# Four graph layers: residuals added by accumulating DMAs, and load and gather steps taken from when buffers are free

### What does this kernel compute?

```python
x = _layernorm(x + _L0_gnn_ref(x, src, dst, ...), axis=-1)   # h = relu(h @ W1 + b1) @ W2 + b2; batch norm
x = _layernorm(x + _L1_gnn_ref(x, edge_index, ...), axis=-1) # attention, layernorm, relu, attention
x = _layernorm(x + _L2_gnn_ref(x, edge_index, ...), axis=-1) # relu(attention + bias)
x = _layernorm(x + _L3_gnn_ref(x, edge_index, ...), axis=-1) # attention + bias
# attention: h = x @ W; alpha = softmax over a node's edges of leaky_relu(a_src[src] + a_dst[dst])
#            out = segment_sum(h[src] * alpha, dst)
```

### Which lines change?

The residual is no longer loaded into a buffer (`res`, `iso_r`) and added by VectorE. Instead VectorE finishes the sum, counts `summed`, and GpSimd issues a DMA that adds the residual from DRAM onto the sum in SBUF. This holds for round 0 of all 49 groups and rounds 2, 3 and 4 of the connected ones, 118 in all. In round 0 `bn_add` is added by VectorE where GpSimd added it to the residual before. VectorE's part is split: `value` at two steps behind, `spread` (the statistics) at three, and all later parts move back by one step. The two buffers of a lone group change places with each group (`value_of`, `kept_of`). The freed space gives `own` a sixth and `got` a seventh buffer. Loads and gathers get their step from when their buffer is free. The destination's part of the attention score (four columns) is stored in the row itself (264 columns, not 260) and comes back with it, where ScalarE copied it to a table `ED` before.

```diff
+def load_steps(units, lead, to_free, to_rows):
+    at, last = {}, {0: -lead}
+    for v in units:
+        if v and v.con:
+            last[v.t + 1] = v.s + to_rows
...
+    for v in units:
+        if v and (v.con or v.t == 0):
+            step = v.s - lead
+            if v.con:
+                step = max(step, last[v.t])
+                if v.before:
+                    step = max(step, v.before.s + to_free)
+            elif v.g >= 3:
+                step = max(step, taken[2, v.g - 3] + to_free)
...
+def gather_steps(units, lead, GOT, to_sum):
...
+        if n >= GOT:
+            steps[n] = max(steps[n], jobs[n - GOT][0].s + to_sum)
+        if n:
+            steps[n] = max(steps[n], steps[n - 1])
...
-        turn[b] = (t + 1, g, n + LAG) if t < 4 else (0, g + FLY, n + LAG + 3)
+        turn[b] = (t + 1, g, n + LAG) if t < 4 else (0, g + FLY, n + LAG)
...
-    RW = C + 4
-    MW = C + 8
+    RW = C + 8
...
-        OWN, GOT, RES, FLY, NORMS = 5, 6, 2, 3, 4
+        OWN, GOT, FLY, NORMS = 6, 7, 3, 4
...
-        TO_VALUE, TO_SCALE, TO_NORM, TO_PRODUCT, TO_TAKE = 2, 3, 4, 5, 6
-        LAG = TO_TAKE - TO_VALUE
+        TO_SUM, TO_SPREAD, TO_SCALE, TO_NORM, TO_PRODUCT, TO_TAKE = 2, 3, 4, 5, 6, 7
+        LAG = TO_TAKE - TO_SPREAD
...
-        gather_at = gather_steps(units, 3)
+        gather_at = gather_steps(units, 3, GOT, TO_SUM)
+        load_at = load_steps(units, 3, TO_PRODUCT, TO_PRODUCT)
...
+            def value_of(v):
+                return iso_buf[v.g // FLY % 2][v.g % FLY]
+            def kept_of(v):
+                return iso_buf[1 - v.g // FLY % 2][v.g % FLY]
...
-                        load(unit(s + 2))
+                        for v in load_at.get(s, []):
+                            load(v)
...
-                    def add_to_residual(v):
-                        if v is None or v.t != 0:
+                    def add_residual(v):
+                        if v is None or not (v.t == 0 or (v.con and v.t > 1)):
                             return
-                        at_least(e, "bn", 1)
+                        at_least(e, "summed", v.added + 1)
                         if v.con:
...
-                            done(tt(r[:], r[:], repeated(bn_add[:], NB), ALU.add), "res_more")
+                            if v.t == 0:
+                                x = xs_dram[:, R0 + v.g * NB:R0 + (v.g + 1) * NB, :]
+                            else:
+                                kept_landed(e, con[KEPT[v.t - 2], v.g])
+                                x = x_dram[v.t - 1][:, v.g * NB:(v.g + 1) * NB, :]
+                            landed(e.dma_start(own[v.b][:, :, 0:C], x, accum_op=ALU.add), f"con_moved{v.b}")
                         else:
...
-                            done(tt(r[:], r[:], repeated(bn_add[:], NB), ALU.add), "iso_more")
+                            landed(e.dma_start(value_of(v)[:], xs_dram[:, v.g * NB:(v.g + 1) * NB, :], accum_op=ALU.add),
+                                   f"iso_moved{v.g % FLY}")
...
                     for s in range(-3, steps + TO_TAKE + 1):
-                        add_to_residual(unit(s))
                         for v, k in gather_at.get(s, []):
                             gather(v, k)
+                        add_residual(unit(s - TO_SUM))
                         scatter(unit(s - TO_PRODUCT))
...
-                        ed = ED[:, v.g * NB:(v.g + 1) * NB, 0:H]
+                        ed = own[v.b][:, :, C + 4:C + 4 + H]
...
+                        if v.t == 0:
+                            if v.i < 2:
+                                at_least(e, "bn", 1)
+                            link(tt(o, o, repeated(bn_mul[:], NB), ALU.mult))
+                            done(tt(o, o, repeated(bn_add[:], NB), ALU.add), "summed")
+                        else:
+                            gathered(v)
+                            if v.t == 3:
+                                done(ts(o, o, 0.0, None, ALU.max), "summed")
+                            elif v.t > 1:
+                                e.sem_inc(sem("summed"), 1)
+
+                    def spread(v):
+                        if v is None:
+                            return
+                        if v.t == 0 or (v.con and v.t > 1):
+                            moved_here = v.moved - (128 if v.t == 4 else 0)
+                            at_least(e, f"con_moved{v.b}" if v.con else f"iso_moved{v.g % FLY}", moved_here)
...
                     for s in range(steps + TO_TAKE + 1):
                         take(unit(s - TO_TAKE))
-                        value(unit(s - TO_VALUE))
+                        value(unit(s - TO_SUM))
                         weigh(unit(s))
+                        spread(unit(s - TO_SPREAD))
                         shift(unit(s - TO_SCALE))
...
-                        e.activation(rows[v.k % 2][:, 2 * j:2 * j + 2, :], p[:, :, 0:RW], ACT.Copy)
-                        r = v.g * NB + 2 * j
-                        done(e.activation(ED[:, r:r + 2, :], p[:, :, RW:RW + 4], ACT.Copy), "rows")
+                        done(e.activation(rows[v.k % 2][:, 2 * j:2 * j + 2, :], p[:, :, 0:RW], ACT.Copy), "rows")
```

More of the change, by code:

```diff
@@ L32 @@
     g: int
+    s: int = 0
     i: int = 0
@@ L38 @@
     kept: int = 0
-    outs: int = 0
-    r: int = 0
+    moved: int = 0
+    added: int = 0
     w: int = 0
@@ L90, in schedule @@
         spaced.append(v)
-    i = k = r = w = job = pair = slot = row_pair = 0
+    i = k = added = w = job = pair = slot = row_pair = 0
     iso_slots = {True: 0, False: 0}
     holds = [None] * OWN
-    loads, kept, outs = [0] * OWN, [0] * OWN, [0] * OWN
-    for v in spaced:
+    loads, kept, moved = [0] * OWN, [0] * OWN, {}
+    for s, v in enumerate(spaced):
         if v is None:
             continue
-        v.i, v.pair, v.slot = i, pair, slot
+        v.s, v.i, v.pair, v.slot = s, i, pair, slot
         i += 1
@@ L108, in schedule @@
                 v.kept = kept[v.b]
[L109 to L114, removed]
             if v.t > 0:
@@ L127, in schedule @@
                 slot += 2
+        if v.t == 0 or (v.con and v.t > 1):
+            v.added = added
+            added += 1
+        chain = (v.con, v.b if v.con else v.g % FLY)
+        moved[chain] = moved.get(chain, 0) + (16 if v.t == 0 or (v.con and v.t > 1) else 0) + (128 if v.t == 4 else 0)
+        v.moved = moved[chain]
         if v.t < 4:
@@ L130, in schedule @@
     return spaced
[L133 to L140, removed]
+def load_steps(units, lead, to_free, to_rows):
[3 more added lines that the diff above has]
+            last[v.t + 1] = v.s + to_rows
+    taken = {(v.t, v.g): v.s for v in units if v and not v.con}
+    for v in units:
[7 more added lines that the diff above has]
+                step = max(step, taken[2, v.g - 3] + to_free)
+            assert step <= v.s
+            at.setdefault(step, []).append(v)
+    return at
+def gather_steps(units, lead, GOT, to_sum):
+    jobs = [(v, k) for v in units if v and v.con and v.t for k in range(v.levels)]
+    steps, free = [], None
+    for v, k in reversed(jobs):
+        free = v.s - lead if free is None else min(v.s - lead, free - 1)
+        steps.insert(0, free)
+    at = {}
+    for n, (v, k) in enumerate(jobs):
+        if n >= GOT:
+            steps[n] = max(steps[n], jobs[n - GOT][0].s + to_sum)
+        if n:
+            steps[n] = max(steps[n], steps[n - 1])
+        assert steps[n] <= v.s
+        at.setdefault(steps[n], []).append((v, k))
     return at
@@ L235, in fast_path @@
         mult = sb("mult", [P, R])
-        WG = {t: sb(f"WG{t}", [P, KC, MW]) for t in range(1, 5)}
+        WG = {t: sb(f"WG{t}", [P, KC, RW]) for t in range(1, 5)}
         W4I = sb("W4I", [P, KC, C])
@@ L475, in _ @@
                     for t in range(1, 5):
-                        go(e.memset(WG[t][:, :, C:MW], 0.0))
+                        go(e.memset(WG[t][:, :, C:RW], 0.0))
                     at_least(e, "win_in", 16 * WIN_ROWS)
@@ L827, in _ @@
                             out_mm(n - 2)
-        OWN, GOT, RES, FLY, NORMS = 5, 6, 2, 3, 4
-        WITH_RES = (0, 2, 3, 4)
+        OWN, GOT, FLY, NORMS = 6, 7, 3, 4
         KEPT = (0, 2, 3)
-        TO_VALUE, TO_SCALE, TO_NORM, TO_PRODUCT, TO_TAKE = 2, 3, 4, 5, 6
-        LAG = TO_TAKE - TO_VALUE
+        TO_SUM, TO_SPREAD, TO_SCALE, TO_NORM, TO_PRODUCT, TO_TAKE = 2, 3, 4, 5, 6, 7
+        LAG = TO_TAKE - TO_SPREAD
         units = schedule(CON, ISO, n_levels, FLY, LAG, OWN)
         steps = len(units)
-        gather_at = gather_steps(units, 3)
+        gather_at = gather_steps(units, 3, GOT, TO_SUM)
+        load_at = load_steps(units, 3, TO_PRODUCT, TO_PRODUCT)
         con = {(v.t, v.g): v for v in units if v and v.con}
         iso = {(v.t, v.g): v for v in units if v and not v.con}
-        last_of = [max(v.i for v in units if v and v.con and v.t == t) for t in range(5)]
-        end_of = [next(v for v in units if v and v.i == last_of[t]) for t in range(5)]
         for b in range(XB):
@@ L848, in fast_path @@
```

(81 more changed lines are left out.)

33 lines of the change are left out of this document (removed).

### What does the profiler show before the change?

The page is one execution under the profiler, slowest core; times in us unless marked ns, Lnnn a source line. Parts: engine busy times, 40 slices in busy tenths (PEclk is TensorE's granted clock), DMA queues, the critical chain, the costliest instruction groups (busy, mean ns, idle before and its releaser), DMA issues.

```text
span 5672.9 us, 54526 instructions
## 1 busy us (share of the span) xinstructions
PE 3644.7 (64%) x18054; PEld 3012.4 (53%) x18054; DVE 3201.5 (56%) x5921; ACT 2433.0 (43%) x5395; POOL 3350.1 (59%) x2715
## 2 busy tenths in 40 slices
PE   5589968998856239967836858457587377314140
PEld 4477857887745137756625647345465256213130
DVE  4766412332212058857657577668586685665574
ACT  1133322332212017766736757445565366333242
POOL 3122576777777733338387176582583861786887
PEclk9799988999978669988968979778798688657565
DMA  3122224533344437756454378375685564544453
GB/s 120 52 89 89 92 65 111 128 123 114 110 109 103 76 126 268 275 145 204 111 162 131 124 239 249 105 226 180 186 290 134 192 216 133 193 160 106 160 153 111
DMA packets 293646, 845.64 MB, mean 149 GB/s; under 512 B 61444, under 2 KB 171150, under 8 KB 238830
## 3 DMA queue, kind: packets, MB, share of 16 engines
q1 hardware_dynamic: 158222, 547.93, 26.0%
q0 software_dynamic: 129088, 290.07, 22.9%
q10 hardware_dynamic: 6048, 4.07, 0.3%
HBM read 516.28 MB, written 325.58 MB: 148 GB/s over the span
## 4 chain that ended last, share of the span: by engine, by line
POOL 19%; PE 16%; DVE 14%; issue 8%; ACT 4%; DMA 3%; POOLq 0%; ACTq 0%; SPq 0%; DVEq 0%
POOL f_got L1005 12%; PE f_psum L1332 6%; PE f_psum L1344 6%; POOL out L1016 4%; DVE f_got L1130 3%; POOL out L1020 3%; DVE f_stats L1175 3%; DVE f_own L1133 2%; DVE f_own L1127 2%; PE f_psum L1321 2%; POOL f_iso_r L994 1%; DMA f_got<-fast_rows,f_pos 1%; ACT f_row L1275 1%; ACT f_xTs L1267 1%; DVE f_own L1156 1%
## 5 line engine op out<-in xcount | busy, mean ns | idle before, releaser
L1005 POOL DMA_INDIRECT f_got<-fast_rows,f_pos x1120 | 1450.4, 1295 | 1043.4 <-issue 599.2
L1332 PE MATMUL f_psum<-f_WG,f_xTs 128*128 128x264 f32 x2944 | 814.4, 410 | 200.9 <-ACT f_xTs L1267 146.9
L1344 PE MATMUL f_psum<-f_WG,f_xTs 128*128 128x256 f32 x2496 | 679.4, 405 | 229.3 <-ACT f_xTs L1267 147.7
L817 PE MATMUL f_psum<-f_W,f_hid 128*128 128x256 f32 x3136 | 732.4, 388 | 92.5 <-DVE f_z L654 92.5
L807 PE MATMUL f_psum<-f_xT,f_W 128*128 128x256 f32 x3136 | 751.5, 395 | 1.3 <-ACT f_xT L749 1.3
L1332 PEld LDWEIGHTS f_psum<-f_WG,f_xTs 128*128 128x128 f32 x2944 | 532.5, 202 | 341.6 <-ACT f_xTs L1267 163.8
L817 PEld LDWEIGHTS f_psum<-f_W,f_hid 128*128 128x128 f32 x3136 | 611.3, 195 | 183.4 <-issue 96.2
L386 POOL DMA_INDIRECT f_xg<-x,f_perm x392 | 387.6, 989 | 522.8 <-DVE f_perm L519 375.5
L807 PEld LDWEIGHTS f_psum<-f_xT,f_W 128*128 128x128 f32 x3136 | 612.9, 201 | 84.7 <-ACT f_xT L749 1.7
L1344 PEld LDWEIGHTS f_psum<-f_WG,f_xTs 128*128 128x128 f32 x2496 | 455.9, 204 | 340.3 <-ACT f_xTs L1267 162.1
L654 DVE COPY f_z<-f_psum 128x512 f32<-128x512 f32 x196 | 132.6, 688 | 890.4 <-PE f_psum L817 889.8
(11 more groups left out here) (234 smaller groups left out, 6145.0 us busy)
## 6 DMA issues: line engine op xcount, KB each, us to landing
fast_rows<-f_row SPq DMA_DIRECT2D x92, 1040.0 KB, 6.0
f_own<-fast_rows SPq DMA_DIRECT2D x92, 1040.0 KB, 8.6
f_res<-fast_x SPq DMA_DIRECT2D x92, 1024.0 KB, 8.0
fast_x<-f_own SPq DMA_DIRECT2D x69, 1024.0 KB, 5.8
fast_x<-f_xg SPq DMA_DIRECT2D x49, 1024.0 KB, 6.0
fast_h<-f_z SPq DMA_DIRECT2D x49, 1024.0 KB, 4.3
f_iso_v<-fast_h SPq DMA_DIRECT2D x26, 1024.0 KB, 4.7
f_iso_r<-fast_x SPq DMA_DIRECT2D x26, 1024.0 KB, 7.9
```

The costliest lines, as they stand in the source:

```text
L817: ins = e.matmul(psum[:, at:at + C], hid[n % 2][:, f, j * P:(j + 1) * P], W2[:, f, :], start=(f == 0), stop=(f == FC - 1))
L1005: landed(e.indirect_dma_start(got[n % GOT][:, j, :], None, rows_dram[v.t], by_index(pos[k][:, col:col + 1])), f"got_in{n % GOT}")
L1332: e.matmul(p[:, i * 512:i * 512 + MW], xT[n % 3][:, k, i * P:(i + 1) * P], WG[v.t + 1][:, k, :], start=(k == 0), stop=False)
L1344: e.matmul(p[:, at:at + C], xT[n % 3][:, k, i * P:(i + 1) * P], w, start=(k == 0), stop=False)
```

### How fast was the old version?

| | before |
|---|---|
| median of 3 (us) | 5676.63 (5673.0 to 5676.65) |
| profiled execution, its own time (us) | 5674.67 |
| span of the profile (us) | 5672.9 |
| TensorE busy | 3644.7 us, 64% |
| VectorE busy | 3201.5 us, 56% |
| ScalarE busy | 2433.0 us, 43% |
| GpSimd busy | 3350.1 us, 59% |
| granted TensorE clock, mean | 0.824 |
| bytes by hardware queue q1 | 547.93 MB, 26.0% of 16 engines' span |
| bytes by GpSimd's software queue q0 | 290.07 MB, 22.9% |

### What happened to the run time?

The edit cost 1.4% of the run time.

The changed kernel takes 5757.48 us (5751.04 to 5761.44), the kernel before 5675.75 us: a ratio of 1.0145, 95% interval 1.0129 to 1.0161. It is 82 us slower. The profiled execution took 5751.04 us, its span is 5749.3 us.

A forecast was written before the change was run, and what follows sets the result against it. No engine always full: VectorE, GpSimd and transfers take turns, GpSimd bounding the last round. About 170 of 229 us kept, with 50 us charged in round 0 and some 15 at the end: net about 105 gained, 5570 us, from 5400 to 5770.

The forecast's parts named there:

- steps of 14 us in rounds 1 to 4 hide: Between VectorE's sum and its statistics in rounds 1 to 4: steps of 14 us hide the residual's landing.
- a landing of 8.0 us: Residual transfers: a plain 1 MB load lands in 8.0 us, an accumulating one probably later.
- GpSimd as the bound: Last round: GpSimd is busy for 164.81 of 200 us, the other 35 us being 0.30 us between each two instructions.
- The charge of 50 us for round 0: Round 0: its 8 us hardly hide the residual's landing, so 50 us were charged there.
- VectorE's saving: VectorE: 46 residual additions, 113 us, and about 8 us for round 3's maximum go; with 107.6 us of waiting, 229 at most.
- The 107.6 us of waiting for GpSimd: VectorE: its 107.6 us of waiting for GpSimd's addition goes as well.
- GpSimd's cost: GpSimd: 118 accumulating transfers at 1.295 us plus 0.3 us add 188 us; 49 additions, 239 us, go; called even.
- The rival's fear: GpSimd issue: 128 x 8 separate pieces cost up to eight times an indirect transfer's 128; slower was given 0.32.
- its slower case: At even 5 us per transfer, 590 us of issue replace 239 us, giving about 5830 us; slower was given 0.32.

### Why was the prediction wrong?

The forecast was a gain of about 105 us, with 5570 us; the change cost 82 us. The time lies just inside the range of 5400 to 5770 us, which was wide enough for that, but on the other side of the kernel before.

The main cause is that VectorE waits between a group's sum and its statistics until GpSimd has issued the residual's transfer and the transfer has landed: 851 us in 91 waits. With VectorE adding 69 of the 118 residuals again, those of the connected groups (nodes with neighbours) in rounds 2 to 4, the kernel took 5716.75 us where it took 5818.13 us with the same buffers and all the accumulating transfers: those 69, with the landings and GpSimd's stops that come with them, cost 101 us, more than the whole loss. With the statistics one step later and the same bytes moved, it took 5673.47 us, and with each transfer cut to an eighth and every wait and order kept 5587.61 us, 84 and 170 us less than the changed kernel's 5757.48.

- **The step that failed: "steps of 14 us in rounds 1 to 4 hide" the landing.** The forecast set a landing of 8.0 us, that of a plain 1 MB load, or somewhat more, against a mean step. Steps were about as long as it said: in rounds 1 to 3 of the kernel before, one unit's statistics followed the last one's after 14.5 to 14.9 us in the mean. But what stands between a sum and its own statistics is not a step's length, it is VectorE's own work: in the changed kernel 8.3, 7.9 and 6.2 us (medians of the connected groups in rounds 2, 3 and 4). Against it stand a landing of 9.9 us in the median from the start of the issue, and ahead of that the wait for GpSimd, which works in order: in round 4, where the forecast itself had GpSimd as the bound, the issue came 10.6 us after the sum in the median, behind gathers and scatters. So the connected groups' residuals cost 421.8 us of waits outside round 0, some 195 of them in round 4. With the statistics one step later the waits for connected residuals fell from 524.8 to 202.0 us over all rounds.
- **The lone groups' residuals were left out of the landing.** Lone groups have no neighbours and fill the steps between. Their residuals are 26 of the 118 transfers and cost 326 us of the 851: 12 of them at the changes of round, the others within the rounds. In the changed kernel 19 of the 26 were issued 10 to 37 us after their sum (20 us in the median of all 26), since 8 to 20 gathers and often the scatters of an older lone group came first on GpSimd. The lone groups' count also takes in eight scatters; with these counted apart the kernel took 5754.15 us, no different, and the residuals alone were waited for 297 us.
- **The charge of 50 us for round 0 was wrong.** From its first to its last batch-norm multiply on a connected group it took 347.9 us before and 351.1 us after. It has 103 us of new waits for connected residuals, and they were made up for within the round. What went from it are GpSimd's additions and VectorE's slower ones beside them (up to 6.5 us); that these paid for the waits is the likely reading, and no run shows it apart.
- **VectorE's saving was right in direction and too small.** 121 us of work was forecast; 242 us went. The additions concerned took 183.3, 61.1 and 63.8 us before; in their place stand 112.3 and 28.2 us, which is 168 us less. The rest is mostly small work on the statistics that ran slower beside GpSimd's additions: the first of these operations took 2.1 us in the mean beside one, 16 times, and 0.19 us otherwise. The 107.6 us of waiting for GpSimd went as forecast.
- **GpSimd's cost was about right.** 188 us was put in for 118 transfers, 153 of them issue (1.295 us each) and the rest 0.3 us behind each; the issue measured 178 us. The forecast called 188 us even with the 239 us taken away, though it is 51 us less; in all GpSimd's busy time fell by 217 us, 134.5 of them on gathers, which took 1.175 us in place of 1.295. The rival's fear, an issue of 5 us or more for 1,024 separate pieces, did not come: it took 1.67 us, against 1.00 us for the lone groups' transfers and 0.99 us for the 128 pieces of an eighth. So its slower case came about, but not by the way it named; how 590 us of issue in place of 239 made 5830 us was not worked out either.
- **What the change gained, and did not show.** With a lone group's successor started three steps later again, as before the change, the kernel took 5822.44 us, 65 us more; with the two extra buffers taken away, 5818.13 us, 61 us more. The buffers were bought with the room of the residual's own, so the gains and the loss come together.

What stays open: how much of the 9.9 us is the addition itself and how much the traffic beside it, since no run moved the same bytes without adding; and what GpSimd's 771 us of stops for VectorE's sums cost by themselves, since no run took them away alone. They fell along with VectorE's waits, to 620 us with the transfers cut to an eighth and to 575 us with the statistics one step later, so neither run tells the two quite apart. The cut to an eighth also moved fewer bytes (a DMA share of 0.53 against 0.69 between 2060 and 5660 us), so a part of its 170 us may be relief of the other transfers.

### What carries over to other kernels?

An addition moved into a DMA leaves the engine's busy time but not the chain: sum, issue, landing and the next use stand one behind the other, and must be weighed against the work that the waiting engine really has in between, not against a mean step. A load of the same data can be issued ahead of the sum; an accumulating transfer onto the sum can't start before it. If one is used, give it more time: here a second step brought back the whole loss, but no gain on the kernel before. Look also at what the issuing engine has to do first; here that was often 10 us and more of gathers and scatters. To issue the residual ahead of them was not tried.

### What did the runs show of the hardware?

- An accumulating transfer of 1 MB from DRAM onto SBUF landed in 8.6 us at best, 9.9 us in the median and 19.5 us at most (connected groups, from the start of the issue); 128 KB landed in 3.3 us in the median. The Trainium skill, "DMA: Bandwidth & Descriptors", section "Anatomy of one DMA", gives, for a DMA issued by GpSimd, a fit of 2.0 us plus bytes over 436e3 per us, which is an estimate of 4.4 us for 1 MB and 2.3 us for 128 KB. Both measured times are above it, and the measurement decides.
- Before the change VectorE's residual addition took 2.29 us in the median and 6.5 us at most. All nine slow ones (6.5 us) began while an addition of GpSimd's was running; five that began first and were overlapped later took 2.29 us, and there GpSimd's addition took 5.4 to 6.6 us, against 4.5 us in its median. Here is a slow one (the timeline of the kernel before):

```profile
2419.17 5.19 POOL L990 TENSOR_TENSOR f_res<-f_res,f_bn_add 128x2048 f32<-128x2048 f32 x1 [14.82 <-DMA f_res<-fast_x]
2420.01 6.50 DVE L1158 TENSOR_TENSOR f_own<-f_own,f_res 128x2048 f32<-128x2048 f32 x1
```

  After the change the batch-norm addition on VectorE took 2.291 to 2.293 us every time. The Trainium skill, "SBUF — State Buffer", section "Who interferes with whom", says that a VectorE instruction with two SBUF inputs contends with a GpSimd instruction that reads SBUF; these traces agree.
- A plain maximum over 128 x 2048 took 1.227 us, about half of the 2.29 us of an addition of two tensors of that shape.
